# Row normalisation in a graph kernel: the factor 1/sqrt(variance + eps) by exp(-0.5 ln(.)) on ScalarE in place of a root on ScalarE and a reciprocal on VectorE

## The chip, the cores and the metric

One Trainium2 chip, one core of it. The metric is the device time of one execution in microseconds; of several runs the median counts. The engines are PE (TensorE, with PEld for its weight loads), DVE (VectorE), ACT (ScalarE), POOL (GpSimd) and SP (SyncE, which here only starts transfers).

## What is computed

A graph of 50,000 nodes with 128 features each and 25,000 edges goes through four blocks, each of them `x = x + block(relu(layernorm(x)))`. Cut to what matters here:

```
def _layernorm(x, axis=-1, eps=1e-05):
    m = jnp.mean(x, axis=axis, keepdims=True)
    v = jnp.var(x, axis=axis, keepdims=True)
    return (x - m) / jnp.sqrt(v + eps)
...
    h = jnp.maximum(_layernorm(x, axis=-1), 0.0)
    x = x + _L0_gnn_ref(h, ...)      # attention over edges, MLP, two batch norms
    h = jnp.maximum(_layernorm(x, axis=-1), 0.0)
    x = x + _L1_gnn_ref(h, ...)      # messages over edges, summed, MLP
    h = jnp.maximum(_layernorm(x, axis=-1), 0.0)
    x = x + _L2_gnn_ref(h, ...)      # hyperbolic sums over edges
    h = jnp.maximum(_layernorm(x, axis=-1), 0.0)
    x = x + _L3_gnn_ref(h, ...)      # filtered messages over edges, MLP
```

## The kernel before

Nodes are worked on in chunks of 512 rows, 128 partitions with J = 4 rows each: 98 chunks. Edges come in tiles of 128, four to a chunk: 49 chunks. The program is a row of stages; each stage (`Stage`) has its own buffers and semaphores and ends with a barrier over all engines, so no stage overlaps the next. Within a stage each engine has its own instruction list, made by `each_phases`: for every c of the loop it emits the listed phases in the listed order, each as (lag, function), the function being called for chunk c - lag. The body of the hardware loop holds `ring` chunks (8 in `first_norm` and `edge_messages`, 4 in the others), and the first and last chunks are written out in front and behind. Engines meet through semaphores alone; `after(eng, sem, v)` is a wait that is dropped while v <= 0.

The class `Norm` (L655 to L699) holds the row normalisation that four stages share. Per chunk: `dve_moments` (VectorE: four `bn_stats` L670, four `bn_aggr` L676), `act_root` (ScalarE: root of variance + eps, a 128x4 tile, L682), `dve_coefs` (VectorE: reciprocal L689, then bias = -mean x factor L691), `act_apply` (ScalarE: four Relus with scale and bias, L697).

- `first_norm` (98 chunks): SP loads x, ScalarE and VectorE normalise, SP stores the result to `normed` (`H`). Beside it VectorE makes the one-hot rows of a sort (`hot`, L357 and L358, two tiles a chunk) and TensorE counts them (L350). Order on VectorE: coefficients of c-2, statistics of c, one-hots; on ScalarE: root of c-1, Relus of c-2.
- `second_norm` (98): loads `uin` (L1518) and x (L718), rescales `uin` on ScalarE (L1534, Identity), adds both on TensorE, normalises, stores twice the width (L1525). Order on ScalarE: rescaling of c-1, Relus of c-4, root of c-3; on VectorE: coefficients of c-4, statistics of c-3.
- `edge_messages` (98 chunks of nodes and 49 of edges): GpSimd gathers the rows of both ends of each edge (L1384, 392 gathers), TensorE makes messages, and beside it the MLP of the nodes, with the normalisation behind it, runs for all chunks without what the edges add. ScalarE: root of c-3, copies and activations of other chunks, Relus of c-3; VectorE: coefficients of c-3, then the rest.
- `edge_update` (49): MLP and normalisation again for the rows that edges end at; GpSimd scatters the normalised rows (L1391, 196 scatters). ScalarE: root of c-4, copy, activation, Relus of c-4.

A fourth row normalisation, in `filter_messages` (L2668, L2673), has its own code and isn't touched: there Ln and Exp stand in the order list as phases of their own with other work between them, behind `act.preload_act_table_set(EXP_LN_SET)` at L2663. The last stage's softplus (class `Ssp`, L2584 to L2589) runs Abs, Exp and Ln one behind the other on ScalarE, each waiting for the one before.

Of the kernel before, what the change touches and what calls it, by code (L numbers as in the profile page):

```python
# [653 lines left out]
class Norm:  # L654


    def __init__(self, nc, st, k):
        self.nc, self.k = nc, k
        self.stats = st.sb("ln_stats", [P, R, J, 6])
        self.mv = st.sb("ln_mv", [P, R, J, 2])  # L660
        self.std = st.sb("ln_std", [P, R, J])
        self.scale = st.sb("ln_scale", [P, R, J])
        self.bias = st.sb("ln_bias", [P, R, J])
        self.halves, self.moments, self.roots, self.coefs = (st.sem("ln_halves"), st.sem("ln_moments"),
                                                             st.sem("ln_roots"), st.sem("ln_coefs"))
        self.scaled, self.tick = st.sem("ln_scaled"), st.sem("ln_tick")

    def dve_moments(self, dve, x, c, u):
# [9 lines left out]

    def act_root(self, act, c, u):
        act.wait_ge(self.moments, c + 1)  # L680
        after(act, self.scaled, c - R + 1)
        self.nc.scalar.activation(self.std[:, u, :], self.mv[:, u, :, 1], ACT.Sqrt,  # L682
                                  bias=self.k.eps_col[:]).then_inc(self.roots, 1)

    def dve_coefs(self, dve, c, u, used):

        dve.wait_ge(self.roots, c + 1)
        used()
        self.nc.vector.reciprocal(self.scale[:, u, :], self.std[:, u, :]).then_inc(self.scaled, 1)  # L689
        dve.wait_ge(self.scaled, c + 1)  # L690
        self.nc.vector.scalar_tensor_tensor(self.bias[:, u, :], self.mv[:, u, :, 0], -1.0, self.scale[:, u, :],  # L691
                                            ALU.mult, ALU.mult).then_inc(self.coefs, 1)

# [27 lines left out]
def first_norm(nc, k, s, x, H, hold, key, other, weight, rec):  # L721
# [3 lines left out]
    with Stage(nc, "norm0") as st:  # L725
        norm = Norm(nc, st, k)
        xin = st.sb("xin", [P, X, J, D])
        h = st.sb("h", [P, R, J, D])
        xl = [st.sem(f"xl{i}") for i in range(X)]
        hs = [st.sem(f"hs{i}") for i in range(R)]  # L730
        h_done = st.sem("h_done")
        counts = KeyCounts(nc, st, k, s, hold, key, other, weight, rec)
        n = s.chunks
        assert n * 2 == s.tiles
        with st.run() as block:

            @block.sync
            def _(sp):
                counts.sp_load(sp)

                def load(c, u):
                    after(sp, h_done, c - X + 1)
                    load_x(nc, sp, s, x, xin[:, u], c, xl[u])

                def store(c, u):
                    sp.wait_ge(h_done, c + 1)
                    sp.dma_start(rows(H, c), h[:, u % R]).then_inc(hs[u % R], 16)
                each_phases(sp, n, [load, (6, store)], X)
                counts.sp_end(sp)
                all_landed(sp, hs, n)  # L750

            @block.gpsimd
            def _(pool):
                counts.pool_clear(pool)

            @block.vector
            def _(dve):
                counts.dve_split(dve)

                def stats(c, u):  # L760
                    if isinstance(c, int) and c == n - 1:
                        dve.wait_ge(xl[u], 16 * (c // X + 2))
                    else:
                        landed(dve, xl, c, u)
                    norm.dve_moments(dve, xin[:, u], c, u % R)

                def coefs(c, u):
                    norm.dve_coefs(dve, c, u % R, lambda: after(dve, h_done, c - R + 1))

                def hot(c, u):  # L770
                    for q in range(2):
                        counts.dve_hot(dve, c * 2 + q, u % 2 * 2 + q)
                each_phases(dve, n, [(2, coefs), (0, stats), (0, hot)], X)
                counts.dve_starts(dve)

            @block.scalar
            def _(act):
                def root(c, u):
                    norm.act_root(act, c, u % R)

                def apply(c, u):
                    sent(act, hs, c, u % R)
                    norm.act_apply(act, h[:, u % R], xin[:, u], c, u % R).then_inc(h_done, 1)
                each_phases(act, n, [(1, root), (2, apply)], X)

            @block.tensor
            def _(pe):
                counts.pe_turn(pe)
                each(pe, s.tiles, lambda t, u: counts.pe_count(pe, t, u), R)
                counts.pe_starts(pe)  # L790
# [710 lines left out]
def second_norm(nc, k, s, x, U, XH, shift_rows, scale2, offset2):  # L1501

    with Stage(nc, "norm1") as st:
# [8 lines left out]
        with st.run() as block:  # L1512
# [15 lines left out]

            @block.scalar
            def _(act):  # L1530
                def scaled(c, u):
                    landed(act, ul, c, u)
                    after(act, x_ps, c - R + 1)
# [61 lines left out]
def edge_messages(nc, k, s, plan, L1, XH, H, out, own, edges, carry, still_rows):  # L1595
# [6 lines left out]
    with Stage(nc, "edge1") as st:  # L1602
# [22 lines left out]
        with st.run() as block:  # L1625
# [59 lines left out]

            @block.scalar
            def _(act):
                act.wait_ge(weights, 16 * 7)

                def root(c, u):  # L1690
# [150 lines left out]
def edge_update(nc, k, s, plan, L1, H, own, kept_rows, edges, carry, still_rows):  # L1841
# [4 lines left out]
    with Stage(nc, "update1") as st:  # L1846
# [12 lines left out]
        with st.run() as block:  # L1859
# [60 lines left out]

            @block.scalar
            def _(act):
                act.wait_ge(weights, 16 * 4)

                def root(c, u):
# [1111 lines left out]
```

## Time and profile before

| | |
|---|---|
| median of 3 runs | 5331.92 us (5328.84 to 5342.7) |
| the profiled execution | 5335.46 us, span 5333.7 us |
| mean granted TensorE clock | 0.868 |
| busy over the span | PE 67%, DVE 71%, ACT 57%, POOL 54% |
| `first_norm` | about 19 to 278 us of the span |
| `second_norm` | about 2651 to 2922 us |
| `edge_messages` | about 2922 to 3490 us |
| `edge_update` | about 3496 to 3780 us |

Times in rows are microseconds from the start of the span, unless marked ns. A row of a timeline gives start, length, engine, line, operation, output <- inputs, count (xN), and in brackets the idle time ahead of it with what ended it. "issue" means that the engine waited for nothing that the profile shows.

### The profile page before, as it was taken

How to read it: one execution, taken by the hardware profiler on the slowest of the kernel's cores; microseconds unless marked ns; L12 is line 12 of the kernel's file. 1: busy time of each engine (PE TensorE's matmuls, PEld its weight loads, DVE VectorE, ACT ScalarE, POOL GpSimd, SP SyncE). 2: the span in 40 equal slices, each digit the busy share in tenths (PEclk: the TensorE clock that was granted, in tenths of full speed). 3: DMA queues.
4: the chain of work that ended last, by engine and by line, in shares of the span. 5: the costliest groups of instructions: out<-in, count | busy, mean ns of one | idle time of the engine just before them, and what ended most of it. 6: DMA issues, size and time to landing. Idle time of an engine off the chain costs nothing. (4 is left out here: it accounts for less than half of the span.)

```text
span 5333.7 us, 93546 instructions
## 1 busy us (share of the span) xinstructions
PE 3558.4 (67%) x18936; PEld 2422.2 (45%) x18936; DVE 3761.2 (71%) x15046; ACT 3062.3 (57%) x8922; POOL 2893.8 (54%) x2795
## 2 busy tenths in 40 slices
PE   3388587999998969999976777756000024447764
PEld 1166466999996744444454555533000001124432
DVE  7888557999997952222287777788488877758763
ACT  5765244555555644555497566655366655559752
POOL 0067674666665642222100777757777744477377
PEclk9999798999999989999999999988555556669987
DMA  5623582111116953333399899956222223332132
GB/s 168 212 60 49 177 250 80 32 30 31 30 30 162 219 140 90 92 91 91 101 399 359 284 311 309 314 172 181 69 74 76 76 89 121 115 95 69 39 89 66
DMA packets 525363, 726.02 MB, mean 136 GB/s; under 512 B 128660, under 2 KB 287892, under 8 KB 525176
## 3 DMA queue, kind: packets, MB, share of 16 engines
q1 hardware_dynamic: 434232, 578.41, 34.7%
q0 software_dynamic: 90944, 145.77, 10.5%
q14 instruction: 149, 1.22, 0.1%
q8 instruction: 38, 0.62, 0.1%
HBM read 411.36 MB, written 326.86 MB: 138 GB/s over the span
## 5 line engine op out<-in xcount | busy, mean ns | idle before, releaser
L1353 ACT ACTIVATE mlp_g<-mlp_psG,mlp_b 128x512 f32<-128x512 f32 x392 | 269.3, 687 | 332.1 <-PE mlp_psG L1329 331.6
L1368 DVE SCALAR_TENSOR_TENSOR mlp_u<-mlp_psU,mlp_b,mlp_t 128x512 f32<-128x512 f32 x98 | 73.6, 751 | 531.6 <-PE mlp_psU L1335 531.6
L1384 POOL DMA_INDIRECT mlp_attr_rows<-in_edge_attr,dst_edge x196 | 195.2, 996 | 457.9 <-DMA attr_sorted<-mlp_attr_rows 424.1
L1384 POOL DMA_INDIRECT edge_from_rows<-normed_stream,edge_twice x196 | 211.2, 1077 | 368.6 <-DVE edge_twice L1724 309.2
L1000 POOL DMA_INDIRECT attend_hs<-normed,attend_gidx x196 | 283.0, 1444 | 212.8 <-ACT attend_gidx L1082 178.5
L2548 PE MATMUL fold_psF<-dst_through,ones 128*128 128x1 f32 x2 | 0.6, 347 | 574.1 <-PEq L142 574.1
L1148 PE MATMUL attend_psM<-ident,attend_prod 128*128 128x128 f32 x3136 | 382.3, 275 | 0.8 <-DVE attend_prod L1070 0.8
L1148 PEld LDWEIGHTS attend_psM<-ident,attend_prod 128*128 128x128 f32 x3136 | 375.2, 192 | 3.6 <-DVE attend_prod L1070 1.4
L1329 PE MATMUL mlp_psG<-mlp_t,mlp_w 128*128 128x512 f32 x784 | 354.3, 595 | 13.1 <-ACT mlp_t L1347 13.1
L1335 PE MATMUL mlp_psU<-mlp_g,mlp_w 128*128 128x512 f32 x784 | 352.3, 592 | 0.0
L1391 POOL DMA_INDIRECT out<-fold_y,dst_last x196 | 194.2, 991 | 224.9 <-ACT fold_y L2516 172.3
L1391 POOL DMA_INDIRECT normed<-update_h,dst_last x196 | 204.8, 1045 | 114.6 <-ACT update_h L697 60.9
L2548 PEld LDWEIGHTS fold_psF<-dst_through,ones 128*128 128x128 f32 x2 | 0.5, 310 | 574.4 <-issue 574.4
L1008 POOL DMA_INDIRECT attended<-attend_y,attend_sidx x196 | 213.7, 1090 | 76.3 <-issue 57.0
L1391 POOL DMA_INDIRECT rec_dst<-dst_sort_recs,moments_place x196 | 191.3, 976 | 113.6 <-issue 73.4
L1027 DVE TENSOR_TENSOR attend_prod<-attend_qvk 128x1024 f32<-128x1024 f32 x196 | 238.5, 1217 | 11.3 <-ACT attend_qvk L1097 11.3
L1391 POOL DMA_INDIRECT out<-update_y,dst_last x196 | 198.2, 1011 | 83.5 <-issue 58.9
L1329 PEld LDWEIGHTS mlp_psG<-mlp_t,mlp_w 128*128 128x128 f32 x784 | 149.4, 191 | 201.7 <-issue 199.4
L1070 DVE TENSOR_TENSOR attend_prod<-attend_prob,attend_qvk 128x1024 f32<-128x1024 f32 x196 | 239.2, 1220 | 2.4 <-PE attend_psM L1148 2.2
L1384 POOL DMA_INDIRECT edge_rows<-normed_stream,dst_key x196 | 205.5, 1048 | 59.7 <-issue 59.7
L1032 DVE TENSOR_REDUCE attend_score<-attend_prod 128x64 f32<-128x1024 f32 x196 | 235.4, 1201 | 0.1
L2562 PE MATMUL fold_psY<-fold_xin,ident 128*128 128x512 f32 x98 | 92.9, 1047 | 213.1 <-DVE fold_res L2449 213.1
(590 smaller groups left out, 12993.0 us busy)
## 6 DMA issues: line engine op xcount, KB each, us to landing
normed_stream<-norm_xh SPq DMA_DIRECT2D x98, 512.0 KB, 4.7
edge_xh<-normed_stream SPq DMA_DIRECT2D x196, 256.0 KB, 6.0
norm_xin<-in_x SPq DMA_DIRECT2D x194, 256.0 KB
normed<-norm_h SPq DMA_DIRECT2D x98, 256.0 KB, 2.0
sum_h<-normed SPq DMA_DIRECT2D x98, 256.0 KB
attended<-sum_y SPq DMA_DIRECT2D x98, 256.0 KB
moments_y<-attended SPq DMA_DIRECT2D x98, 256.0 KB
mlp_out<-moments_turned SPq DMA_DIRECT2D x98, 256.0 KB
```

Source lines behind the costliest of these rows:

```text
L1000: pool.indirect_dma_start(out=hs[:, u, :], out_offset=None, in_=H, in_offset=bass.IndirectOffsetOnAxis(ap=gidx[:, u:u + 1], axis=0), bound ...
L1008: pool.indirect_dma_start(out=Y, out_offset=bass.IndirectOffsetOnAxis(ap=sidx[:, u:u + 1], axis=0), in_=y[:, u, :], in_offset=None, bounds ...
L1027: nc.vector.tensor_tensor(prod[:, u % 2].rearrange("p (h g d) -> p h g d", h=HEADS, g=HEADS), q4, k4, ALU.mult).then_inc(prod_done, 1)
L1032: nc.vector.tensor_reduce(score[:, u % (2 * G), :], prod[:, u % 2].rearrange("p (a d) -> p a d", d=DH), AX.X, ALU.add).then_inc(score_done, 1)
L1070: nc.vector.tensor_tensor(prod2[:, u % 2].rearrange("p g (h d) -> p g h d", h=HEADS), p4, v4, ALU.mult).then_inc(mix_done, 1)
L1148: last = nc.tensor.matmul(psM[v][:], prod2[:, v, g, :], k.ident[:], start=g == 0, stop=g == HEADS - 1)
L1329: nc.tensor.matmul(psG[m][:], w1[:, m * P:(m + 1) * P], t[:, u, :], start=True, stop=True).then_inc(G_ps, 1)
L1335: last = nc.tensor.matmul(psU[u % 2][:], w2[:, m, :], g[:, u % 2, m, :], start=m == 0, stop=m == M - 1)
L1353: nc.scalar.activation(g[:, u % 2, m, :], psG[m][:], ACT.Gelu, bias=b1[:, m:m + 1]).then_inc(G_sb, 1)
L1384: pool.indirect_dma_start(out=dst, out_offset=None, in_=table, in_offset=bass.IndirectOffsetOnAxis(ap=idx, axis=0), bounds_check=bound, oo ...
L1391: pool.indirect_dma_start(out=table, out_offset=bass.IndirectOffsetOnAxis(ap=idx, axis=0), in_=src, in_offset=None, bounds_check=bound, oo ...
L2562: nc.tensor.matmul(psY[i % 2][:], k.ident[:], xin[:, i % 2].rearrange("p j d -> p (j d)"), start=True, stop=False)
```

## The change

In `Norm`, ScalarE computes ln(variance + eps) and then exp(-0.5 x) of it, straight into `scale`. Between the two it waits for its own Ln, and for the slot of `scale` to be free. VectorE's reciprocal goes, and with it VectorE's wait for its own reciprocal; the bias now waits for the Exp. The four stages that use `Norm` preload the set of tables that holds both functions, as their first ScalarE instruction.

```diff
--- before.py
+++ after.py
@@ -658,11 +658,11 @@
         self.nc, self.k = nc, k
         self.stats = st.sb("ln_stats", [P, R, J, 6])
         self.mv = st.sb("ln_mv", [P, R, J, 2])
-        self.std = st.sb("ln_std", [P, R, J])
+        self.log = st.sb("ln_log", [P, R, J])
         self.scale = st.sb("ln_scale", [P, R, J])
         self.bias = st.sb("ln_bias", [P, R, J])
-        self.halves, self.moments, self.roots, self.coefs = (st.sem("ln_halves"), st.sem("ln_moments"),
-                                                             st.sem("ln_roots"), st.sem("ln_coefs"))
+        self.halves, self.moments, self.logs, self.coefs = (st.sem("ln_halves"), st.sem("ln_moments"),
+                                                            st.sem("ln_logs"), st.sem("ln_coefs"))
         self.scaled, self.tick = st.sem("ln_scaled"), st.sem("ln_tick")
 
     def dve_moments(self, dve, x, c, u):
@@ -678,16 +678,15 @@
 
     def act_root(self, act, c, u):
         act.wait_ge(self.moments, c + 1)
-        after(act, self.scaled, c - R + 1)
-        self.nc.scalar.activation(self.std[:, u, :], self.mv[:, u, :, 1], ACT.Sqrt,
-                                  bias=self.k.eps_col[:]).then_inc(self.roots, 1)
+        self.nc.scalar.activation(self.log[:, u, :], self.mv[:, u, :, 1], ACT.Ln, bias=self.k.eps_col[:]).then_inc(self.logs, 1)
+        act.wait_ge(self.logs, c + 1)
+        after(act, self.coefs, c - R + 1)
+        self.nc.scalar.activation(self.scale[:, u, :], self.log[:, u, :], ACT.Exp, scale=-0.5).then_inc(self.scaled, 1)
 
     def dve_coefs(self, dve, c, u, used):
 
-        dve.wait_ge(self.roots, c + 1)
+        dve.wait_ge(self.scaled, c + 1)
         used()
-        self.nc.vector.reciprocal(self.scale[:, u, :], self.std[:, u, :]).then_inc(self.scaled, 1)
-        dve.wait_ge(self.scaled, c + 1)
         self.nc.vector.scalar_tensor_tensor(self.bias[:, u, :], self.mv[:, u, :, 0], -1.0, self.scale[:, u, :],
                                             ALU.mult, ALU.mult).then_inc(self.coefs, 1)
 
@@ -775,6 +774,7 @@
 
             @block.scalar
             def _(act):
+                act.preload_act_table_set(EXP_LN_SET)
                 def root(c, u):
                     norm.act_root(act, c, u % R)
 
@@ -1528,6 +1528,7 @@
 
             @block.scalar
             def _(act):
+                act.preload_act_table_set(EXP_LN_SET)
                 def scaled(c, u):
                     landed(act, ul, c, u)
                     after(act, x_ps, c - R + 1)
@@ -1685,6 +1686,7 @@
 
             @block.scalar
             def _(act):
+                act.preload_act_table_set(EXP_LN_SET)
                 act.wait_ge(weights, 16 * 7)
 
                 def root(c, u):
@@ -1920,6 +1922,7 @@
 
             @block.scalar
             def _(act):
+                act.preload_act_table_set(EXP_LN_SET)
                 act.wait_ge(weights, 16 * 4)
 
                 def root(c, u):
```

## Rows read from the trace of the kernel before

**Rows 1.** Windows: first_norm, second_norm; busy us (count) PE, PEld, DVE, ACT, POOL; PEclk, DMA share, GB/s

```profile
39.00:273.00 234.00, 86.02 (x388) 25.42 (x388) 210.35 (x1350) 176.24 (x481) 0.00 (x0) 1.00 0.66 209
2663.00:2910.00 247.00, 188.61 (x948) 127.18 (x947) 198.74 (x1033) 223.05 (x562) 0.00 (x0) 1.00 1.03 393
```

**Rows 2.** Timeline of one period of first_norm: start, us, engine, line

```profile
106.46 0.17 DVE L689 RECIPROCAL norm_ln_scale<-norm_ln_std 128x4 f32<-128x4 f32 x1
...
106.66 0.17 DVE L691 SCALAR_TENSOR_TENSOR norm_ln_bias<-norm_ln_mv,norm_ln_scale 128x4 f32<-128x4 f32 x1
...
106.92 1.65 ACT L697 ACTIVATE norm_h<-norm_xin,norm_ln_bias,norm_ln_scale 128x128 f32<-128x128 f32 x4 [0.55 <-DVE norm_ln_bias L691]
...
108.48 0.28 ACT L682 ACTIVATE norm_ln_std<-norm_ln_mv,eps_col 128x4 f32<-128x4 f32 x1
...
108.66 0.27 DVE L358 TENSOR_SCALAR norm_hot_lo<-src_sort_iota,src_sort_low 128x196 bf16<-128x196 f16 x1
...
108.84 0.17 DVE L689 RECIPROCAL norm_ln_scale<-norm_ln_std 128x4 f32<-128x4 f32 x1
```

**Rows 3.** Timeline, VectorE: first reciprocal of first_norm and its 97th

```profile
39.25 0.17 DVE L689 RECIPROCAL norm_ln_scale<-norm_ln_std 128x4 f32<-128x4 f32 x1
...
272.40 0.17 DVE L689 RECIPROCAL norm_ln_scale<-norm_ln_std 128x4 f32<-128x4 f32 x1
```

**Rows 4.** Timeline, VectorE: the reciprocals behind a loop start in first_norm

```profile
111.54 0.18 DVE L689 RECIPROCAL norm_ln_scale<-norm_ln_std 128x4 f32<-128x4 f32 x1 [0.23 <-issue]
...
114.06 0.17 DVE L689 RECIPROCAL norm_ln_scale<-norm_ln_std 128x4 f32<-128x4 f32 x1
```

**Rows 5.** Timeline of second_norm, ScalarE: early periods and the last regular one

```profile
2663.83 0.80 ACT L1534 ACTIVATE norm_z<-norm_uin,bn_offset,bn_scale 128x512 f32<-128x512 f32 x1
...
2665.93 0.30 ACT L682 ACTIVATE norm_ln_std<-norm_ln_mv,eps_col 128x4 f32<-128x4 f32 x1
2666.12 0.81 ACT L1534 ACTIVATE norm_z<-norm_uin,bn_offset,bn_scale 128x512 f32<-128x512 f32 x1
...
2910.01 0.81 ACT L1534 ACTIVATE norm_z<-norm_uin,bn_offset,bn_scale 128x512 f32<-128x512 f32 x1 [0.66 <-DMA norm_uin<-mlp_out]
```

**Rows 6.** Waits, 2663 to 2910 us: who waited for whom, us, times, longest

```profile
ACT norm_z L1534 <- DMA norm_uin<-mlp_out: 20.6, 68, 1.3
```

**Rows 7.** Source lines L1384, L1391: ns min/median/max, first and last start us

```profile
L1384 POOL DMA_INDIRECT edge_from_rows<-normed_stream,edge_twice x196: 992/997/1471, 2923.7 to 3457.2; - x196
...
L1391 POOL DMA_INDIRECT normed<-update_h,dst_last x196: 971/972/1515, 3514.6 to 3777.9; - x196
```

**Rows 8.** Lines, filter_messages, ScalarE: busy us, mean ns, idle before us <-releaser

```profile
L2668 ACT ACTIVATE edge_vlog<-edge_mv,eps_col 128x4 f32<-128x4 f32 x49 | 14.7, 300 | 11.2 <-DVE edge_mv L2758 11.2
L2673 ACT ACTIVATE edge_scale<-edge_vlog 128x4 f32<-128x4 f32 x49 | 9.3, 189 | 0.1
```

**Rows 9.** Timeline of the last stage, ScalarE: two softplus pairs, Exp then Ln

```profile
5103.19 0.63 ACT L2586 ACTIVATE update_ssp_dec<-update_ssp_mag 128x512 f32<-128x512 f32 x1
5103.85 0.72 ACT L2589 ACTIVATE update_ssp_log<-update_ssp_dec,half_col 128x512 f32<-128x512 f32 x1
...
5108.39 0.63 ACT L2586 ACTIVATE update_ssp_dec<-update_ssp_mag 128x512 f32<-128x512 f32 x1
5109.13 0.72 ACT L2589 ACTIVATE update_ssp_log<-update_ssp_dec,half_col 128x512 f32<-128x512 f32 x1
```

**Rows 10.** Waits of ScalarE in edge_update, 3505 to 3760 us

```profile
ACT update_h L697 <- DMA normed<-update_h,dst_last: 61.2, 35, 3.7
```

**Rows 11.** Timeline, ScalarE: the table load at the start of first_norm

```profile
19.06 1.28 ACT L682 ACT_TABLE_LOAD   x1 [7.93 <-PEq L142]
```

**Rows 12.** Timeline, ScalarE's first work in second_norm, edge_messages, edge_update

```profile
2655.08 0.81 ACT L1534 ACTIVATE norm_z<-norm_uin,bn_offset,bn_scale 128x512 f32<-128x512 f32 x1 [6.05 <-DMA norm_uin<-mlp_out]
...
2931.08 0.59 ACT L1696 COPY edge_rT<-edge_psT 128x512 f32<-128x512 f32 x1 [12.22 <-PE edge_psT L1785]
...
3500.02 0.59 ACT L1931 COPY update_rT<-update_psT 128x512 f32<-128x512 f32 x1 [13.11 <-PE update_psT L1951]
```

## Prediction of what the change does to the time

> **What bounds the kernel now.** I read the stages one by one, because the four that own a row normalisation are limited by four different things. The windows view gives each engine's busy time and the share of the DMA engines in a stretch. In `first_norm` [rows 1] VectorE is busy 210 of 234 us, ScalarE 176 and the DMA engines have a share of 0.66; in `second_norm` [rows 1] the DMA share is 1.03 and ScalarE is busy 223 of 247 us. Then the timeline of one period of `first_norm` [rows 2]. The reader is to see two things there. VectorE goes from one-hot to reciprocal to bias to statistics without a hole: the reciprocal at 108.84 starts 0.18 us after the one-hot at 108.66, the same step as from any one-hot to its successor. ScalarE waits 0.55 us in the period for the bias of L691. So VectorE sets the pace, 2.38 us a chunk (106.46 to 108.84). Over the stage it is (272.40 - 39.25)/96 = 2.43 us [rows 3]: every eighth period is longer, as the loop body of eight chunks begins again (0.23 us of "issue" ahead of the reciprocal at 111.54 [rows 4]).
>
> Is the factor itself on that path? The order in the loop says no. In one pass ScalarE does the root of chunk c-1 and then the Relus of c-2, while VectorE's coefficients are those of c-2. The root at 108.48 [rows 2] is therefore not the one that the reciprocal at 108.84 uses; that one is a whole period older.
>
> `second_norm` runs at (2910.01 - 2663.83)/93 = 2.65 us a chunk [rows 5]. Before the queues fill it ran at 2666.12 - 2663.83 = 2.29 us, with the rescaling L1534 starting 0.19 us behind the root: that is ScalarE's own pace. Afterwards ScalarE waits for the load of `uin`, 20.6 us over 68 waits [rows 6]. So the transfers set the pace, and ScalarE has 2.65 - 2.29 = 0.36 us of slack a chunk, not all of it booked as a wait.
>
> `edge_messages` and `edge_update` are paced by GpSimd's indirect DMAs [rows 7]: 196 pairs of gathers that start between 2923.7 and 3457.2 are 2.74 us apart, 1.37 a gather, and 196 scatters from 3514.6 to 3777.9 are 1.35 us apart, both back to back.
>
> **The change part by part.** *VectorE loses the reciprocal*, 98 + 98 + 98 + 49 = 343 times. In `first_norm` the step from its start to the start of L691 is 0.20 us (106.46 to 106.66 [rows 2]; the 98 such steps are 0.20 to 0.22 us and add up to 20.2). L691 then follows the one-hot at the distance at which the reciprocal did, with the same two waits ahead of it (its input, and `used`), and both were met a period before. 98 x 0.205 = 20.1 us, all of it on VectorE's path. In the other three stages VectorE is not the bound and this is worth 0. The most it could be is 0.20 x 245 = 49 us if it were; I take 0, because the gathers and scatters leave no hole for it [rows 7].
>
> *ScalarE gains an Exp and a wait for its own Ln.* Both functions run in the last row normalisation of this kernel, in `filter_messages`, on the same 128x4 tile [rows 8]: Ln 300 ns, Exp 189 ns, so Ln is no dearer than the root (0.28 to 0.30). The wait between them isn't in those rows, as other work lies between. The nearest are the softplus steps of the last stage, each of which waits for its own predecessor on ScalarE [rows 9]: 5103.19 + 0.63 to 5103.85 leaves 0.03 us, 5108.39 + 0.63 to 5109.13 leaves 0.11. I take 0.03, the common one. A root of 0.30 us was followed by the next instruction 0.19 us after its start (2665.93 to 2666.12 [rows 5]; 0.21 elsewhere), an overlap of about 0.1. Now it is 0.30 + 0.03 for the Ln, which overlaps with nothing, and 0.19 - 0.09 for the Exp: 0.43. So each pair costs 0.22 us of ScalarE's time (0.30 with the longer gap), and the factor is ready 0.22 us later, against 0.20 that the reciprocal took.
>
> Where does this lie? In `first_norm` ScalarE needs 1.56 us for four Relus up to the root (106.92 to 108.48 [rows 2]), then 0.43: 1.99 against VectorE's new period of 2.43 - 0.205 = 2.22, or 2.18 within a body. It is covered, with 0.2 us left; ScalarE is what comes next. In `second_norm` ScalarE's own pace becomes 2.29 + 0.22 = 2.51 against 2.65. The cover is the wait for `uin`. It isn't perfect: after a late transfer the stage catches up with periods under 2.51, and of the periods between the two rows that carry the rate ten were so short; lifting these to 2.51 costs 0.8 us in all. With the gap of 0.11 (2.59) the same count gives 3 us, at 2.64 it gives 6.5, at 2.70 11 and at 2.80 19. In `edge_update` ScalarE waits before its Relus for scatters to land, 61 us over 35 waits [rows 10], which swallows 0.22; in `edge_messages` the gathers go on alone. Both 0, between -1 and +2 for filling and running out.
>
> *Four table loads at the starts of stages.* One replaces the load that the first root has now (1.28 us, behind 7.93 us of idle [rows 11]), three are new. They are issued first in their stage, before ScalarE waits for anything, and ScalarE idles 6.1, 12.2 and 13.1 us ahead of its first work there [rows 12]. I take 0; if that cover were gone, 3 x 1.28 = 3.8 us.
> The Trainium skill, page "ScalarE: Activation LUTs", section "What ACT_TABLE_LOAD costs", speaks against the change here: it counts about 1380 ns of drain with each switch of set, 2.66 us in all. By the page three uncovered switches would be an estimated 8.0 us and not 3.8; under idle stretches of 6 us and more both are nothing.
>
> *The sum.* -20.1 + 0.8 + 0 = -19.3 us. On the profiled execution (span 5333.7, 5335.5 with what lies around it) that gives a span of 5314.4. The median of the three runs lies 3.5 us under the profiled one; 5331.9 - 19.3 = 5312.6, say 5313.
>
> **The rivals.** *ScalarE takes over in `second_norm`.* For it: ScalarE is already the busiest engine there, and 0.36 us of slack meet 0.22 to 0.30. Against it: it needs a gap of 0.16 us or more, and the softplus rows show 0.03 and 0.11. With a pace of 2.64 to 2.80 it eats 6.5 to 19 us of the gain: 5318 to 5331, centre 5322.
>
> *VectorE's path in `first_norm` isn't all execution.* Behind a loop start the periods are 2.70 (108.84 to 111.54), 2.52 (to 114.06) and about 2.44 us where all others are 2.38; there the issue of instructions holds VectorE, not their length [rows 2, 4]. If those three in eight save nothing, 36 x 0.205 = 7.4 us are missing: 5320. Against it: an instruction less is also less to issue.
>
> *Slower: the same stage, further.* Every 0.01 us of ScalarE's period above 2.65 is paid 98 times. To be 16 us slower in all it must lose 36 us, a pace of about 3.0 us, so the pair would have to cost 0.7 us more than the root did and not 0.22. No row here has an own wait of half a microsecond on ScalarE. 5350.
>
> *The preloaded set doesn't hold.* If in the loops a load came ahead of each Ln and each Exp, ScalarE would pay 2 x 1.28 us per chunk [rows 11]: 4.55 against 2.43 in `first_norm` and 5.1 against 2.65 in `second_norm`, over 440 us for these two stages, about 5770. Against it: in `filter_messages` the same pair runs beside Relus and copies behind the same preload, with 0.1 us of idle before the Exp [rows 8]. The rescaling L1534 (Identity) is the one function that those rows don't show.
> By the Trainium skill, same page, section "Table sets: the hidden batching unit", Identity is in every set and exp and ln share this one; the trace agrees for exp, ln and Relu.
>
> **How the numbers follow.** What a measurement of this kernel can tell from no change is about 0.3%, 16 us; the forecast of -19 lies only just beyond it. Forecast (gain of 16 to 22): 0.56. ScalarE in `second_norm`: 0.20. Issue in `first_norm`: 0.14. No gain for another reason: 0.02. These three are "same", 0.36. Slower in `second_norm`: 0.05, set lost: 0.03. Together 0.08 slower. The range reaches down to the whole 20.1, the 1 us at the run-out and 5 us for medians that differ from draw to draw (the three runs span 14), 5306, and up over both "same" rivals to 5333.
>
> **What would show it.** In the profile after: the period of `first_norm` at 2.18 to 2.22 us with the bias of L691 0.18 us behind the one-hot, and ScalarE's wait for it at 0.15 us instead of 0.55; Exp starting 0.33 us after Ln; in `second_norm` a rate still near 2.65 and the wait for `uin` shrunk from 20.6 us to a few; gathers and scatters at 1.37 and 1.35; four table loads inside idle stretches and none in a loop. I'm wrong if the Exp comes 0.45 us or more behind the Ln, if VectorE shows holes ahead of L691 that end with the Exp, or if `second_norm` is longer by more than 3 us.

## The result, and the profile after

| | before | after |
|---|---|---|
| median (4 runs each) | 5332.45 us (5328.84 to 5342.7) | 5300.57 us (5298.07 to 5302.39) |
| ratio | | 0.9936 (95%: 0.9920 to 0.9952) |
| profiled execution, its span | 5335.46, 5333.7 | 5298.07, 5296.4 |

The change saves 31.9 us where 19.3 was forecast, and the time lies under the range. Between the two profiled executions 37.4 us are gone, a little more than between the medians, and it is these 37.4 that the table splits, by the starts of operations that bound each stretch.

| stretch, us | before | after | difference | forecast |
|---|---|---|---|---|
| `first_norm`, first to last one-hot | 235.6 | 215.8 | -19.8 | -20.1 |
| sort, attention, statistics, and last gather to first scatter | | | -2 | 0 |
| `second_norm`, last gather of edge attributes to first gather of `edge_messages` | 310.2 | 313.9 | +3.7 | +0.8 |
| `edge_messages`, first to last gather | 534.8 | 521.6 | -13.2 | 0 |
| `edge_update`, first to last scatter | 263.3 | 257.8 | -5.5 | 0 |
| behind it, last scatter to the last scatter of the kernel | 1545.0 | 1544.7 | -0.3 | 0 |

So `first_norm` gave what was forecast, `second_norm` cost more, and some 19 us came from two stages that were put down at nothing.

The page of the kernel after, busy time (share of the span) and instructions:

```profile
PE 3545.2 (67%) x18877; PEld 2419.1 (46%) x18936; DVE 3696.4 (70%) x14703; ACT 3129.8 (59%) x9268; POOL 2874.5 (54%) x2795
```

Its windows (columns as in [rows 1]), of `first_norm`, `second_norm`, `edge_messages`, `edge_update`:

```profile
39.00:253.00 214.00, 85.39 (x388) 25.30 (x386) 192.43 (x1251) 196.11 (x578) 0.00 (x0) 1.00 0.72 228
2645.00:2892.00 247.00, 183.46 (x919) 123.54 (x917) 177.00 (x913) 231.31 (x640) 0.00 (x0) 1.00 1.03 386
2906.00:3428.00 522.00, 400.36 (x2075) 275.73 (x2076) 386.31 (x1342) 351.43 (x838) 402.81 (x392) 0.94 0.97 309
3483.00:3741.00 258.00, 145.44 (x636) 91.99 (x634) 199.15 (x737) 149.50 (x377) 198.53 (x196) 0.82 0.57 171
```

In `first_norm` VectorE (192 of 214 us) and ScalarE (196) are now equally busy, against 210 and 176 of 234 [rows 1]. In `second_norm` ScalarE has gone from 223 to 231 us of the same 247.

One period of `first_norm` after, timeline:

```profile
77.90 0.28 ACT L681 ACTIVATE norm_ln_log<-norm_ln_mv,eps_col 128x4 f32<-128x4 f32 x1
...
78.09 0.26 DVE L358 TENSOR_SCALAR norm_hot_lo<-src_sort_iota,src_sort_low 128x196 bf16<-128x196 f16 x1
...
78.21 0.20 ACT L684 ACTIVATE norm_ln_scale<-norm_ln_log 128x4 f32<-128x4 f32 x1
78.27 0.15 DVE L690 SCALAR_TENSOR_TENSOR norm_ln_bias<-norm_ln_mv,norm_ln_scale 128x4 f32<-128x4 f32 x1
...
78.52 1.65 ACT L696 ACTIVATE norm_h<-norm_xin,norm_ln_bias,norm_ln_scale 128x128 f32<-128x128 f32 x4
...
80.44 0.15 DVE L690 SCALAR_TENSOR_TENSOR norm_ln_bias<-norm_ln_mv,norm_ln_scale 128x4 f32<-128x4 f32 x1
```

The bias (now L690) stands 0.18 us behind the one-hot, where the reciprocal stood [rows 2], and comes back after 2.17 us instead of 2.38. The Relus follow with no wait of their own.

GpSimd's lines in the two edge stages after (ns min/median/max, first and last start), against [rows 7]:

```profile
L1384 POOL DMA_INDIRECT edge_from_rows<-normed_stream,edge_twice x196: 992/997/1488, 2906.0 to 3426.3; - x196
...
L1391 POOL DMA_INDIRECT normed<-update_h,dst_last x196: 971/972/1552, 3483.1 to 3740.9; - x196
```

Minimum and median are those of before to the nanosecond. The maximum is far above them in both kernels, so a minority of long transfers makes the difference. Which these are, the experiments tell.

### The profile page after: what moved, and what is told of

It is laid out like the page before. It is cut to its first block and busy times, and to the rows that moved or that the text cites. A ratio compares the mean times of both kernels' runs of the same rounds, so it can differ in the third digit from the quotient of the medians.

```text
span 5296.4 us, 93490 instructions
## 1 busy us (share of the span) xinstructions
PE 3545.2 (67%) x18877; PEld 2419.1 (46%) x18936; DVE 3696.4 (70%) x14703; ACT 3129.8 (59%) x9268; POOL 2874.5 (54%) x2795
## 5 line engine op out<-in xcount | busy, mean ns | idle before, releaser
L1384 POOL DMA_INDIRECT mlp_attr_rows<-in_edge_attr,dst_edge x196 | 195.1, 996 | 458.5 <-DMA attr_sorted<-mlp_attr_rows 424.7
L1384 POOL DMA_INDIRECT edge_from_rows<-normed_stream,edge_twice x196 | 202.0, 1031 | 372.3 <-DVE edge_twice L1726 312.9
L1391 POOL DMA_INDIRECT out<-fold_y,dst_last x196 | 194.0, 990 | 223.6 <-ACT fold_y L2519 170.6
L1391 POOL DMA_INDIRECT normed<-update_h,dst_last x196 | 199.4, 1017 | 113.9 <-ACT update_h L696 59.7
L1391 POOL DMA_INDIRECT rec_dst<-dst_sort_recs,moments_place x196 | 191.8, 978 | 110.7 <-issue 73.7
L1391 POOL DMA_INDIRECT out<-update_y,dst_last x196 | 197.8, 1009 | 84.3 <-issue 58.8
L1335 PEld LDWEIGHTS mlp_psU<-mlp_g,mlp_w 128*128 128x128 f32 x784 | 149.2, 190 | 187.2 <-issue 187.2
## 6 DMA issues: line engine op xcount, KB each, us to landing
edge_xh<-normed_stream SPq DMA_DIRECT2D x196, 256.0 KB, 6.4
norm_xin<-in_x SPq DMA_DIRECT2D x194, 256.0 KB
normed<-norm_h SPq DMA_DIRECT2D x98, 256.0 KB, 2.0
sum_h<-normed SPq DMA_DIRECT2D x98, 256.0 KB
attended<-sum_y SPq DMA_DIRECT2D x98, 256.0 KB
moments_y<-attended SPq DMA_DIRECT2D x98, 256.0 KB
mlp_out<-moments_turned SPq DMA_DIRECT2D x98, 256.0 KB
```

The source lines that it names most:

```text
L1335: last = nc.tensor.matmul(psU[u % 2][:], w2[:, m, :], g[:, u % 2, m, :], start=m == 0, stop=m == M - 1)
L1384: pool.indirect_dma_start(out=dst, out_offset=None, in_=table, in_offset=bass.IndirectOffsetOnAxis(ap=idx, axis=0), bounds_check=bound, oo ...
L1391: pool.indirect_dma_start(out=table, out_offset=bass.IndirectOffsetOnAxis(ap=idx, axis=0), in_=src, in_offset=None, bounds_check=bound, oo ...
```

## The experiments

Diffs are against the kernel after unless said otherwise, and cut to the lines that matter. Where it says "one run" the kernel ran once, beside one or more runs of the kernel before on its chip; such a total says little, as the kernel before alone gave 5319 to 5343 us, and the argument rests on the stretches in its trace. For `edge_messages` I give the excess: the time from first to last gather less 509.7 us, which is 392 times 1.00 us of gather and 0.30 of issue. It is 25.1 in the kernel before and 11.9 after.

### Which stage pays: e1, e2, e9

These three are the kernel before with the changed class, `NormLog`, and its preload in some of the stages; the others keep the old class `Norm`, and the diffs are against the kernel before.

```diff
# e1: the change in first_norm alone
-        norm = Norm(nc, st, k)      # L726
+        norm = NormLog(nc, st, k)
```

> The change in first_norm alone; the three other normalisations as before. All theories: first_norm 19.5 us shorter than before, second_norm at 2.65 us a chunk. They part in edge_messages: if the 13 us that it lost after the change came from the change there (theory A: its own Exp and missing reciprocal move VectorE's work against the gathers), the 392 gathers take 535 us again (2923.7 to 3458.5 before) with some 75 of them over 1.05 us, and edge_update's scatters 263 us; total about 5313. If the 13 us are what edge_messages varies by from run to run or come from what stands ahead of it (theory B), the gathers take anything down to 522 us here too, total 5300 to 5313.

5308.69 us, ratio 0.9957 (0.9941 to 0.9974) to 5330.02. First to last one-hot 215.9 us, `second_norm` 311.7, excess of the gathers 25.0, scatters 263.0. So the whole 20 us of `first_norm` come from the change there, and the edge stages stay as before when their own norms do: their gain is no late effect of `first_norm`.

```diff
# e2: everywhere but in second_norm (second_norm keeps the old class, L1504)
-        norm = Norm(nc, st, k)      # L726, L1603, L1847
+        norm = NormLog(nc, st, k)
```

> The change in first_norm, edge_messages and edge_update, second_norm as before. second_norm at 2.65 us a chunk instead of 2.69, so 3 to 4 us less than the changed kernel: about 5297. Theory A: gathers 522 us and scatters 258 us as in the changed kernel, since both stages hold the change. Theory B: gathers between 520 and 535 us at random.

5291.21 us, ratio 0.9931 (0.9913 to 0.9948). `second_norm` 308.0, excess 12.8, scatters 256.0. The new factor in `edge_messages` and `edge_update` brings their gain by itself, and `second_norm` is better off without it.

```diff
# e9: in second_norm alone
-        norm = Norm(nc, st, k)      # L1504
+        norm = NormLog(nc, st, k)
```

> The change in second_norm alone, the three others as before. If ScalarE is the bound of second_norm after the change, its periods repeat as after the change (2.51, 2.61, 2.65, 2.90 with the loop body of four chunks), the wait for uin falls from some 20 us to about 5, and from the last gather of the stage ahead to the first gather of edge_messages it takes 313 to 317 us as in the runs that hold the change there, against 308 to 312 in those that don't. Since nothing else changed, 3 to 6 us slower than the kernel before beside it. first_norm, the gathers (535 us) and the scatters (263 us) as before. If the change costs second_norm nothing and the differences so far are chance: 308 to 312 us.

One run, 5340.12 us against 5328.33. `second_norm` 314.6, first one-hots 235.6, excess 23.1, scatters 263.7. The stage is as long as in the kernel after, and nothing else gains. The 11.8 us between the two totals are more than the stage can explain, and no more than single runs of one kernel differ by.

### Which half of the change brings it: e3, e4, e12

```diff
# e3: the root stays on ScalarE and writes into scale, the reciprocal is gone
-        ...activation(self.log[:, u, :], self.mv[:, u, :, 1], ACT.Ln, bias=...)
-        act.wait_ge(self.logs, c + 1)
-        ...activation(self.scale[:, u, :], self.log[:, u, :], ACT.Exp, scale=-0.5)
+        ...activation(self.scale[:, u, :], self.mv[:, u, :, 1], ACT.Sqrt, bias=...)
```

> VectorE's half of the change in all four stages: the root stays and writes the factor's place, the reciprocal is left out (so the rows are scaled by the deviation and not by its inverse), nothing is added on ScalarE, no preload. first_norm: 20 us less than before, as after the change (VectorE is its bound). second_norm: 2.65 us a chunk, no cost, as ScalarE keeps its 2.29. edge_messages, theory A (collisions of gathers with VectorE's adds whose two inputs lie in SBUF; which gathers collide depends on where VectorE's work falls): a gather time that differs from both 522 and 535 us is likely, and the long gathers are those that start inside one of the two adds. Theory of traffic (C: gathers are long where the DMA queues are full): the long ones have nothing to do with the adds. Total 5300 to 5312.

5295.99 us, ratio 0.9932 (0.9915 to 0.9949). One-hots 215.8, `second_norm` 312.7, excess 14.6, scatters 258.5. Without any Ln or Exp the gain in three stages is that of the kernel after.

```diff
# e4: Ln and exp(+0.5 ln) on ScalarE, and the reciprocal kept on VectorE
+        self.nc.vector.reciprocal(self.scale[:, u, :], self.std[:, u, :]).then_inc(self.scaled, 1)
+        dve.wait_ge(self.scaled, c + 1)
```

> ScalarE's half of the change in all four stages: Ln, then exp(+0.5 x) gives the root, VectorE takes the reciprocal of it as before; output as before. first_norm: no gain, 2.38 us a chunk in the body, since VectorE keeps its work: 0 us. second_norm: +4 us or more (2.69 a chunk), as ScalarE carries the Exp and the factor comes later by all of it. edge_messages: theory A another number again, theory B 522 to 535 at random. edge_update the same. Total about 5325 to 5340.

5335.64 us (10 runs), ratio 1.0009 (0.9999 to 1.0018). One-hots 235.6, `second_norm` 316.0, excess 21.5, scatters 264.5. ScalarE's side of the change brings nothing in `first_norm` and `edge_update`, and in `edge_messages` at most the 3.6 us between 25.1 and 21.5, where other kernels with the old class there have 25.0 and 23.1. The gain comes from the instruction that VectorE no longer has, in the edge stages too.

```diff
# e12: the kernel after, with an idle reciprocal and its wait in edge_messages
+        if self.junk is not None:
+            self.nc.vector.reciprocal(self.junk[:, u, :], self.scale[:, u, :]).then_inc(self.junked, 1)
+            dve.wait_ge(self.junked, c + 1)
```

> The changed kernel, and in edge_messages alone VectorE again takes a reciprocal ahead of the bias and waits for it, but into a spare buffer that nobody reads; 0.2 us of VectorE a chunk, output unchanged. If what shortens the gathers is that VectorE's adds fall 0.2 us earlier against them, this takes it back: about 57 to 62 gathers held by the add of still_rows, each for some 0.33 us instead of 0.15, gather time 530 to 535 us instead of 522. If it is the shorter way to the factor or something on ScalarE, it stays at 521 to 525.

One run, 5307.84 us against 5334.19 before. Excess 21.0 in the one stage that was touched; scatters 256.1 and one-hots as after. Kernels that run this stage as the kernel after does have an excess of 11.8 to 15.2, those with a reciprocal there 21.5 to 25.1. So a result that nobody reads brings most of the 13 us back (9 of them against the kernel after, 6 against e13, its repetition on the same chip), and yet nobody waits for VectorE there: GpSimd's gathers are issued with the same 0.30 us between them. The three kernels in the lines view, GpSimd, 2850 to 3800 us (busy us, mean ns of one, idle before by releaser); kernel before:

```profile
L1384 POOL DMA_INDIRECT edge_from_rows<-normed_stream,edge_twice x196 | 211.2, 1077 | 368.6 <-DVE edge_twice L1724 309.2 <-issue 58.2 <-PE edge_psD L1797 1.2
```

The kernel after:

```profile
L1384 POOL DMA_INDIRECT edge_from_rows<-normed_stream,edge_twice x196 | 202.0, 1031 | 372.3 <-DVE edge_twice L1726 312.9 <-issue 56.7 <-PE edge_psD L1799 1.5
```

With the idle reciprocal (e12):

```profile
L1388 POOL DMA_INDIRECT edge_from_rows<-normed_stream,edge_twice x196 | 206.5, 1054 | 372.5 <-DVE edge_twice L1730 313.1 <-issue 57.0 <-PE edge_psD L1803 2.1
```

The time is in the length of the transfers (1077, 1031, 1054 ns), not in idle time between them.

### What makes a gather long: e5, e6, e7

Timeline of `edge_messages` in the kernel before, GpSimd and two of VectorE's adds:

```profile
3088.63 0.66 DVE L1751 TENSOR_TENSOR edge_o<-edge_x,still_rows 128x512 f32<-128x512 f32 x1
3088.76 1.40 POOL L1384 DMA_INDIRECT edge_from_rows<-normed_stream,edge_twice  x1 [0.31 <-issue]
3089.21 0.68 DVE L1765 TENSOR_TENSOR edge_o<-edge_o,edge_h 128x512 f32<-128x512 f32 x1
...
3090.46 1.00 POOL L1384 DMA_INDIRECT edge_rows<-normed_stream,dst_key  x1 [0.30 <-issue]
...
3270.86 0.69 DVE L1746 TENSOR_TENSOR edge_x<-edge_psB,edge_xh 128x512 f32<-128x512 f32 x1
3271.10 1.00 POOL L1384 DMA_INDIRECT edge_from_rows<-normed_stream,edge_twice  x1 [0.30 <-issue]
```

The first gather starts 0.13 us into L1751, whose two inputs are both in SBUF, and ends at 3090.16: 0.87 us behind the end of that add (3089.29). The last starts 0.24 us into an add of the same size with one input in PSUM (L1746, `edge_psB`) and takes 1.00, where the distance of 0.87 would make 1.32. The same place after the change:

```profile
3101.87 0.99 POOL L1384 DMA_INDIRECT edge_rows<-normed_stream,dst_key  x1 [0.30 <-issue]
...
3102.31 0.66 DVE L1753 TENSOR_TENSOR edge_o<-edge_x,still_rows 128x512 f32<-128x512 f32 x1
...
3102.89 0.68 DVE L1767 TENSOR_TENSOR edge_o<-edge_o,edge_h 128x512 f32<-128x512 f32 x1
3103.17 1.27 POOL L1384 DMA_INDIRECT edge_from_rows<-normed_stream,edge_twice  x1 [0.30 <-issue]
```

Again 3103.17 + 1.27 = 3104.44, which is 3103.57 + 0.87. The gather of 3101.87 was running when the add began and is not long; nor is the add. Over all gathers of both kernels the length is the larger of 1.00 us and (end of the add - start of the gather + 0.87), to 0.04 us, for these two adds only (one more gather, 0.06 us too long, starts during an operation at the stage's start). In L1746 24 of the gathers before start in its first 0.5 us, where these adds hold, and none of them is long. Before, L1751 holds 56 gathers by 19.7 us in all and L1765 19 by 5.8; after, 35 by 5.2 and 28 by 7.2.

```diff
# e5: ahead of the add that makes x2 (L1748), one more with both inputs in SBUF, read by nobody
+  nc.vector.tensor_tensor(spare[:, u], every_row(still_rows), xh[:, u, :, D:2 * D], ALU.add)
# e6: the same, with one input in PSUM
+  nc.vector.tensor_tensor(spare[:, u], psB[u % 2][:]..., xh[:, u, :, D:2 * D], ALU.add)
```

> The changed kernel with one more VectorE add per chunk in edge_messages, 128x512, both inputs in SBUF (still_rows and the second half of xh, into a spare buffer), ahead of the add that makes x2; output unchanged. Theory A (a gather that starts while VectorE runs an add with two SBUF inputs is held until that add ends): there are three such adds per chunk instead of two, gathers are now held by the new one as well, for some 10 to 17 us in all, and the 392 gathers take 530 to 545 us instead of 522. Theory C (full DMA queues make gathers long): VectorE's work is longer by 0.66 us a chunk as in the next run, and both runs show the same gather time, 515 to 530 us.

> The control: the same extra add at the same place with the same output buffer and length, but one input in PSUM (psB) and one in SBUF. Theory A: no gather is held by the new add; the two old adds hold gathers as their places now fall, 5 to 25 us in all, gather time 515 to 535 us, and no long gather starts inside the new add. Theory C: same as the run before.

One run each: 5291.51 us with the SBUF add, 5301.57 with the PSUM one, 5326.64 before; none of the 10 us between the two lies in `edge_messages` (518.9 and 518.0). The added line in e5 (VectorE's lines, count, busy us, mean ns, idle before):

```profile
L1748 DVE TENSOR_TENSOR edge_spare<-still_rows,edge_xh 128x512 f32<-128x512 f32 x89 | 60.7, 682 | 6.1 <-PE edge_psB L1815 5.8
```

and in e6:

```profile
L1748 DVE TENSOR_TENSOR edge_spare<-edge_psB,edge_xh 128x512 f32<-128x512 f32 x87 | 59.2, 681 | 6.2 <-PE edge_psB L1815 5.8
```

The adds cost VectorE the same. What I expected of e5 did not come: the excess is 9.2, less than without the add. In its trace the new add holds 10 gathers by 2.2 us in all. 40 more begin in its last 0.12 us, where the formula gives no hold, and 27 begin 0.12 to 0.02 us before its start; all these are free. In e6 51 gathers began inside the new add and none is long (excess 8.3), but only 6 of them in its first 0.55 us, where an add with two SBUF inputs would have held them. So the pair agrees on what an add can hold, and is a weak test of it; the 24 gathers in L1746 say more. It can't give a price for an add either: an added add moves VectorE against the gathers, and where they meet matters more than how many adds there are.

```diff
# e7: both adds with two SBUF inputs left out of edge_messages
-  nc.vector.tensor_tensor(o[:, u], x2[:, u], every_row(still_rows), ALU.add).then_inc(part_done, 1)
+  dve.sem_inc(part_done, 1)
-  nc.vector.tensor_tensor(o[:, u], o[:, u], h2[:, u], ALU.add).then_inc(o_done, 1)
+  dve.sem_inc(o_done, 1)
```

> The changed kernel without the two adds per chunk in edge_messages whose inputs both lie in SBUF (o = x2 + still_rows and o = o + h2; the rows of out from this stage are zeros). Theory A: no gather over 1.05 us but by exception, the gathers at the 1.30 us that the instruction and its issue take, 510 us in all, so edge_messages about 12 us shorter than in the changed kernel. Theory C: the transfers of the stage stay the same, the long gathers stay, 520 us or more.

One run, 5284.35 us against 5326.64. Its gathers (columns as in [rows 7]):

```profile
L1384 POOL DMA_INDIRECT edge_from_rows<-normed_stream,edge_twice x196: 991/997/1026, 2908.6 to 3416.3; - x196
...
L1384 POOL DMA_INDIRECT edge_rows<-normed_stream,dst_key x196: 994/998/1010, 2909.9 to 3417.6; - x196
```

No gather is longer than 1.03 us; 509.0 us from first to last, an excess of nothing. These two adds are the whole of it. The transfers of the stage are all still there, so that full DMA queues, the rival in the expectations, are not what made gathers long.

### The held transfers as something to repair: e11, e13, e14

```diff
# e11, e14: e2, and in edge_update still_rows is copied into PSUM once, and L1918 of before reads it there
+  nc.vector.tensor_copy(still_ps[:], still_rows[:]).then_inc(moved_in, 1)
+  dve.wait_ge(moved_in, 1)
-  nc.vector.tensor_tensor(o[:, u], x2[:, u], every_row(still_rows), ALU.add).then_inc(o_done, 1)
+  nc.vector.tensor_tensor(o[:, u], x2[:, u], every_row(still_ps), ALU.add).then_inc(o_done, 1)
```

> The kernel of the change in all but second_norm, and in edge_update the row vector still_rows copied once into a free PSUM bank, from which the add behind the statistics reads it; so this add has one input in SBUF and one in PSUM. Theory A: no scatter is held by this add any more, where it held 12 to 15 for 4 to 5 us; those held by the other add with two SBUF inputs (rst) may shift. Scatter time 250 to 254 us instead of 256 to 258. Theory C: no change, 256 to 258. Gathers 522 us.

> The changed kernel once more, to stand beside the next on the same chip: about 5299, second_norm 313 to 317 us from last gather to first gather, gathers 522, scatters 258.

> The kernel of e11 (change in all but second_norm, and still_rows in PSUM for the add of edge_update) timed: second_norm 308 to 313 us, scatters 254 instead of 258: 4 us and 4 us less than the changed kernel, about 5291.

e11, one run: 5295.41 us against 5328.33, scatters 253.6. e13 is the kernel after once more, e14 is e11 once more, both beside the kernel before (5334.19): e13 5300.22, ratio 0.9942 (0.9925 to 0.9959); e14 5283.43 (5282.08 to 5285.57), ratio 0.9912 (0.9895 to 0.9929). GpSimd's scatters in the lines view, the kernel after:

```profile
L1391 POOL DMA_INDIRECT normed<-update_h,dst_last x196 | 199.4, 1017 | 113.9 <-ACT update_h L696 59.7 <-issue 53.6 <-DMA normed<-update_h,dst_last 0.6
```

and e11:

```profile
L1439 POOL DMA_INDIRECT normed<-update_h,dst_last x196 | 195.2, 996 | 114.8 <-ACT update_h L744 57.8 <-issue 56.4 <-DMA normed<-update_h,dst_last 0.6
```

In `edge_update` before, L1918 held 30 scatters by 9.0 us, L1906, a `scalar_tensor_tensor` with two SBUF inputs, 10 by 3.5, and L1831, the same instruction on 128x128 with two SBUF inputs, 18 by 1.7. After the change these are 18 by 5.5, 7 by 2.6 and 5 by 0.5. With its input in PSUM the add holds none, in e11 and in e14; L1906 still holds 12. e14 is 16.8 us faster than e13, more than I had expected; the stages say where: `second_norm` 8.8 (306.3 against 315.1), scatters 4.9 (253.7 against 258.6), gathers 2.9 (521.5 against 524.4). It beats both kernels. Only the 4.9 us are the PSUM input's: `edge_messages` is the same code in both, and `second_norm` took 313.3 us in e11, the same kernel, so how much of its 8.8 would come again isn't shown.

### What second_norm pays: e8, e10

```diff
# e8: a second Ln into an idle tile, in first_norm and second_norm
+        self.nc.scalar.activation(self.junk[:, u, :], self.mv[:, u, :, 1], ACT.Ln, bias=self.k.eps_col[:])
```

> The changed kernel with each Ln issued twice (the first into a spare buffer) in first_norm and second_norm, about 0.2 us more of ScalarE a chunk; output unchanged. If ScalarE is now the bound of second_norm (periods of 2.51, 2.61, 2.65 and 2.90 us that repeat with the loop body of four chunks), its 98 chunks take 18 to 22 us more than after the change, 2.89 us a chunk. If the transfers still are, 0 to 6 us more. In first_norm ScalarE has 0.2 us of cover left by my account, so 0 to 5 us more; were the cover used up already, 20 us more.

One run, 5314.78 us against 5326.64. One-hots 215.9: another 0.2 us of ScalarE is free in `first_norm`. `second_norm` 326.5, 12 us longer than the 314.8 that the new form needs on the mean, between the two expectations. 98 x 0.2 is 20, so some slack was left, but over half of the added time is paid.

```diff
# e10: ScalarE's loop in second_norm with eight chunks in the body, not four
-  each_phases(act, n, [(1, scaled), (4, normed), (3, root)], R)
+  each_phases(act, n, [(1, in_ring(scaled)), (4, in_ring(normed)), (3, in_ring(root))], 2 * R)
```

> The changed kernel with ScalarE's loop in second_norm written out for eight chunks a body instead of four; same instructions in the same order otherwise. If the cost in second_norm is ScalarE's own pace including the start of each body (0.29 us of issue and longer hand-overs in the two periods behind it), half of that goes: about 2.90 + 2.65 + 2.61 + 5 x 2.51 = 20.7 us for eight chunks, 2.59 a chunk, under the 2.65 of the transfers, so the stage goes back to the pace of the transfers, and the wait for uin grows again: 308 to 312 us from last gather to first gather, total 3 to 6 us less than the changed kernel. If the length of the Exp pair in itself is the bound, the body doesn't matter and it stays at 313 to 317 us.

One run, 5299.09 us against 5328.33; `second_norm` 314.7, where 308 to 312 was expected. ScalarE's waits in the stage, the kernel after:

```profile
ACT norm_z L1535 <- DMA norm_uin<-mlp_out: 4.1, 10, 0.9
ACT norm_z L1535 <- issue: 4.0, 14, 0.3
```

and e10:

```profile
ACT norm_z L1535 <- DMA norm_uin<-mlp_out: 8.7, 14, 1.2
ACT norm_z L1535 <- issue: 2.0, 7, 0.3
```

Half of the loop starts are gone, and some of the time went into the wait for the transfer. The start of the body is part of ScalarE's pace, but taking it out brings nothing that this one run shows.

## Why the prediction was right and wrong

*`first_norm`: right, to half a microsecond.* 98 x 0.205 = 20.1 stood against -19.8. The period within a body is 2.17 us (2.18 was forecast), the bias stands at 0.18 behind the one-hot, and ScalarE's wait for it between 39 and 253 us fell from 52.9 us over 88 times to

```profile
ACT norm_h L696 <- DVE norm_ln_bias L690: 6.4, 30, 0.4
DVE norm_ln_bias L690 <- ACT norm_ln_scale L684: 1.9, 9, 0.3
```

The second row is the hole ahead of L691 that I had named as the sign of an error. It is there, with 1.9 us over 9 times, and the stage is 0.3 us short of the forecast gain: too small to matter. The rival by which the periods behind a loop start save nothing (7.4 us) falls with the 215.8. The cover of 0.2 us on ScalarE was real: e8 used it up and the stage kept its length.

*Ln and Exp: the price was right for half the pairs.* Within `second_norm` the Exp comes 0.32 to 0.34 us behind the Ln in 54 pairs and 0.40 to 0.42 in 44. The long ones are the two pairs behind each start of the loop body; with eight chunks in the body (e10) only 20 of 98 are long. I took the short gap for all and kept the long one as the bound; never 0.45, which I had named as the limit.

*`second_norm`: the mechanism was right, the term mis-sized.* Forecast +0.8, by the longer gap 3. Five kernels with the old form need 310.2, 311.7, 308.0, 313.3 and 306.3 us (mean 309.9; the last two are one and the same kernel), seven with the new one 312.9 to 316.6 (mean 314.8): +4.9. "Longer by more than 3 us" was a sign of being wrong that I had named, and it came. The waits for `uin` fell from 20.6 us over 68 [rows 6] to 4.1 over 10, so the slack is gone, as said, and the transfers no longer set the pace but in few periods. The rows of ScalarE's rescaling after:

```profile
2724.30 0.81 ACT L1535 ACTIVATE norm_z<-norm_uin,bn_offset,bn_scale 128x512 f32<-128x512 f32 x1 [0.29 <-DMA norm_uin<-mlp_out]
2726.95 0.81 ACT L1535 ACTIVATE norm_z<-norm_uin,bn_offset,bn_scale 128x512 f32<-128x512 f32 x1
2729.57 0.80 ACT L1535 ACTIVATE norm_z<-norm_uin,bn_offset,bn_scale 128x512 f32<-128x512 f32 x1
2732.08 0.80 ACT L1535 ACTIVATE norm_z<-norm_uin,bn_offset,bn_scale 128x512 f32<-128x512 f32 x1
2734.97 0.81 ACT L1535 ACTIVATE norm_z<-norm_uin,bn_offset,bn_scale 128x512 f32<-128x512 f32 x1 [0.29 <-issue]
```

The pace of 2.51 us (2729.57 to 2732.08) is the one forecast, but it holds in one period of four. The others are 2.65, 2.62 (with the longer gap ahead of it) and 2.89, where the body of four begins with 0.29 us of issue: 2.67 on the mean against transfers of 2.65. This pattern repeats through most of the stage. I had counted the pace from two early periods of the old form and left out what I had counted in `first_norm`, the start of the loop body [rows 4]. That is the rival "ScalarE takes over", below its smallest price of 6.5 us. How the 4.9 us split is open. e10 shows that the body's start isn't all of it, and e3, which has no Exp at all, needs 312.7, inside the old form's 306.3 to 313.3 and just under the new form's least.

*`edge_messages` and `edge_update`: the step that failed.* "I take 0, because the gathers and scatters leave no hole for it", and the sign "gathers and scatters at 1.37 and 1.35" with it: they came at 1.33 and 1.32. There is no hole, and the conclusion was still wrong: the length of a transfer is no constant, it hangs on what VectorE does when the transfer starts. The sign stood in [rows 7]: a maximum of 1471 and 1515 ns over medians of 997 and 972. The average of 1.37 us a gather, which I read as the pace of the queue, was 1.30 and 0.065 of holds. With the reciprocal gone from VectorE's list, its add with two SBUF inputs comes earlier against the gathers. The median gather that the first add holds starts 0.16 to 0.19 us into it in the kernels with a reciprocal there (before, e1, e4, e9, and e12 with the idle one), and 0.42 in those without (after, e2, e3, e10). It is held that much less: 0.35 us (19.7/56) before and 0.15 (5.2/35) after. e4 and e12, in which the reciprocal stays or comes back, and e3, in which it alone goes, show that the instruction on VectorE is the cause and not ScalarE's part. Why a shift of that size lasts over the whole stage, and does not wash out, isn't shown; e5 says that the meeting is no matter of chance.

The Trainium skill, page "SBUF — State Buffer", section "Who interferes with whom", has the rule: a VectorE instruction with two SBUF inputs contends with a GpSimd instruction that reads SBUF, and the second to start waits. The trace agrees in which operations hold (L1751, L1765, L1918, L1906; never L1746 with its PSUM input) and in that the running transfer is left alone. It doesn't agree in that the second to start waits where VectorE is second: the add of 3102.31 starts during the gather of 3101.87, 0.55 us before that ends, and takes its 0.66 us. The same section reports that `tensor_tensor` did not stall a DMA, and infers that the descriptors of one need only the write side. The measurement decides: 75 gathers before were held by such adds.

*Table loads: right.* There are four in the stages of `Norm`, one each, none in a loop. (Elsewhere one goes, at L1103, and one comes, at L2530.) Timeline of `second_norm`'s start after:

```profile
2629.03 1.28 ACT L1531 ACT_TABLE_LOAD   x1 [1.86 <-PEq L142]
...
2631.62 0.81 ACT L1535 ACTIVATE norm_z<-norm_uin,bn_offset,bn_scale 128x512 f32<-128x512 f32 x1 [1.31 <-DMA norm_uin<-mlp_out]
```

Behind the 1.28 us ScalarE still waits 1.31 for its data: covered, with any drain that might come on top.

*The sum.* -19.8 came as forecast, +4.9 in place of +0.8 (+3.7 between the two profiles), and about -19 in place of 0. Two errors of opposite sign, of which only the smaller had a bound in the range. That gathers and scatters gain nothing was a statement on a resource whose rows varied, and it needed a bound on its other side: the excess over the minimum, 25 us in `edge_messages`, was to be read from the trace.

## What to carry to other kernels

A back-to-back train of transfers isn't a fixed rate. Compare its median and maximum, and where they differ, look what starts or ends with the long ones, before a change on another engine is put down at zero; count the excess over the minimum as a bound. Of a loop's pace take whole bodies, with their start, not a period that happens to be undisturbed. And where GpSimd's indirect transfers set the pace, VectorE operations with two SBUF inputs next to them cost transfer time that no wait shows; reading one input from PSUM takes it away.

## What the runs showed of the hardware

- An indirect transfer of GpSimd that starts while VectorE runs an operation with two SBUF inputs (0.66 to 0.75 us on 128x512) ends no earlier than 0.87 us (gathers) or 0.85 us (scatters) behind that operation's end; one that starts 0.02 us or more ahead of it, or in an operation of 0.69 us with one PSUM input, takes its 1.00 or 0.97 us. The operation itself keeps its 0.66 and 0.68 us beside a running transfer.
- A pair of ScalarE instructions on 128x4, the second waiting for the first, steps by 0.33 or by 0.41 us, 54 and 44 times in `second_norm`; the 44 are the first two behind each start of the loop body.
- The start of a hardware loop's body is seen on ScalarE as 0.29 us of issue, and on VectorE as 0.23 to 0.3.
